# Moving the attention scores between the transposes and the value products in a fused transformer block

**Trace summary.** One profiled execution on the slowest core, in us unless ns is written; L12 is line 12 of the kernel. 1 busy time (PEld: TensorE's weight loads), 2 busy tenths in 40 slices (PEclk: granted clock), 3 DMA queues, 4 the chain that ended last, 5 costly groups with the idle time before them and its releaser, 6 DMA issues.

```text
span 908.7 us, 22600 instructions
## 1 busy us (share of the span) xinstructions
PE 776.4 (85%) x8722; PEld 630.1 (69%) x8722; DVE 591.2 (65%) x1692; ACT 600.9 (66%) x1656; POOL 215.0 (24%) x274
## 2 busy tenths in 40 slices
PE   5776888899988998899988998889988898889776
PEld 2454666677767786677766786677766786667676
DVE  5786744885667655785667756785657756442655
ACT  3475575787667765687568766688558876487533
POOL 3113021112411133112511132212421132100335
PEclk8968799999999999999999999999999999989988
DMA  9310110200221001200121011200131011200100
GB/s 320 133 36 19 60 54 12 77 2 25 66 68 45 25 25 65 89 3 24 42 89 48 2 48 65 89 1 25 36 94 48 1 43 36 88 2 1 40 26 23
DMA packets 32874, 45.27 MB, mean 50 GB/s; under 512 B 3337, under 2 KB 28177, under 8 KB 32545
## 3 DMA queue, kind: packets, MB, share of 16 engines
q1 hardware_dynamic: 29648, 37.53, 12.4%
q0 software_dynamic: 2304, 6.29, 2.3%
q10 hardware_dynamic: 816, 0.00, 0.0%
HBM read 32.52 MB, written 14.97 MB: 52 GB/s over the span
## 4 chain that ended last, share of the span: by engine, by line
PE 60%; DVE 12%; ACT 8%; issue 5%; DMA 2%; POOL 1%; DVEq 0%; POOLq 0%; ACTq 0%; SPq 0%
PE ps_units L1152 24%; PE ps_y L1290 10%; PE ps_units L1210 6%; PE ps_units L1396 4%; PE ps_units L1379 3%; PE ps_units L1215 3%; PE ps_scores L1336 3%; PE ps_turned L1352 2%; PE ps_scores L1327 2%; ACT hid L1016 2%; ACT probs L1049 1%; DVE late L1678 1%; DVE hid L1628 1%; DVE hn L1611 1%; DVE loT L1678 1%
## 5 line engine op out<-in xcount | busy, mean ns | idle before, releaser
L1061 ACT ACTIVATE probs<-probs,row_inv 128x192 f32<-128x192 f32 (+2 forms) x384 | 146.4, 452 | 135.9 <-DVE row_inv L1666 135.9
L1049 ACT ACTIVATE probs<-ps_scores,row_min 128x192 f32<-128x192 f32 (+2 forms) x384 | 160.0, 427 | 14.9 <-DVE row_min L1657 8.1
L1152 PE MATMUL ps_units<-xT,wqkv 128*128 128x512 f32 x384 | 103.9, 409 | 17.3 <-DVE loT L1678 8.0
L1152 PEld LDWEIGHTS ps_units<-xT,wqkv 128*128 128x128 f32 x384 | 70.0, 191 | 40.9 <-issue 12.3
L1290 PE MATMUL ps_y<-wprojT,hid_parts 128*128 128x256 f32 x720 | 98.1, 287 | 0.0
L1290 PEld LDWEIGHTS ps_y<-wprojT,hid_parts 128*128 128x128 f32 x720 | 91.2, 190 | 6.2 <-issue 4.6
L1152 PE MATMUL ps_units<-h_parts,wfcT 128*128 128x512 f32 x336 | 90.8, 405 | 4.9 <-DVE h_parts L1569 2.2
L1379 PE MATMUL ps_units<-probsT,v 64*64 64x128 f32 x1008 | 51.1, 289 | 37.7 <-ACT full L971 10.0
L1049 ACT ACTIVATION_READ_ACCUMULATOR probs<-ps_scores,row_min 128x1 f32 x384 | 78.4, 204 | 0.0
L1152 PEld LDWEIGHTS ps_units<-h_parts,wfcT 128*128 128x128 f32 x336 | 59.8, 191 | 19.1 <-issue 9.3
L1352 PEld LDWEIGHTS ps_turned<-ident,probs 64*128 64x128 f32 x1280 | 48.0, 140 | 33.5 <-issue 28.5
(11 more groups left out here) (212 smaller groups left out, 1681.7 us busy)
## 6 DMA issues: line engine op xcount, KB each, us to landing
xa<-in_L_attn_x SPq DMA_DIRECT2D x8, 512.0 KB, 4.2
normed_rows<-hn SPq DMA_DIRECT2D x8, 512.0 KB, 2.9
lx<-in_L_attn_x SPq DMA_DIRECT2D x8, 512.0 KB, 3.9
hn<-routed_out SPq DMA_DIRECT2D x7, 512.0 KB, 3.9
routed_out<-zero_rows SPq DMA_DIRECT2D x14, 256.0 KB, 4.2
out_x<-hid SPq DMA_DIRECT2D x12, 256.0 KB, 2.2
gates_ab<-mod_rows SPq DMA_DIRECT2D x16, 128.0 KB, 3.9
full<-mod_rows SPq DMA_DIRECT2D x7, 256.0 KB, 4.2
```

Of the source, the lines that this page charges most:

```text
L1049: ins = act.activation(probs[:, n % 2, a, probs_columns(s, part)], ps_scores[:, part, a * SEL + lo:a * SEL + hi], ACT.Exp, bias=row_min[:, ...
L1061: ins = act.activation(rows, rows, ACT.Identity, scale=row_inv[:, n % 2, part, a:a + 1])
L1152: ins = pe.matmul(ps, w(wi, k, w_cols), a(ai, k, a_cols), start=(n == 0), stop=(n == 3 * KD - 1))
```

**Old kernel.**

| what | before |
|---|---|
| median of 3 runs | 912.31 us (910.3 to 912.46) |
| profiled execution, its own time | 910.47 us |
| its span in the profile | 908.7 us |
| TensorE matmul busy | 776.4 us (85%) |
| VectorE busy | 591.2 us (65%) |
| ScalarE busy | 600.9 us (66%) |
| GpSimd busy | 215.0 us (24%) |

**Computes.**

```python
h = _layernorm(x, axis=-1) * (1 + ca) + sa
# light: windows of 64 queries against 192 keys, 8 heads of 64
sim = jnp.einsum('bhnid,bhnjd->bhnij', qw * scale, kk)
attn = jax.nn.softmax(sim, axis=-1)
lo = jnp.einsum('bhnij,bhnjd->bhnid', attn, vv)
light_out = lo.reshape(...) @ wo_l
# heavy: the 256 queries and 256 keys that two routers choose
hsim = jnp.einsum('bhid,bhjd->bhij', hq * scale, hk)
hattn = jax.nn.softmax(hsim, axis=-1)
ho = jnp.einsum('bhij,bhjd->bhid', hattn, hv)
x = x + ga * (light_out + heavy_out)
h = _layernorm(x, axis=-1) * (1 + cb) + sb
x = x + gb * spikes(square(relu(h @ W_fc.T)) @ W_proj.T)
```

**Change tried.** The tables of units, row stages and GpSimd steps by slot become one list of items for each phase, of which each engine takes its own. On TensorE the scores of the pair two ahead are issued in each phase between turn and attend; before, the scores of the pair one ahead opened the phase. The scores of pair 1 are issued once before the first phase. `SCORES_FIRST` names the phases in which the scores stand ahead of attend, and it names all 12 for the first, the middle and the last batches. Half units `Y0` and `Y1` are defined and not used.

```diff
+SCORES_FIRST = {
+    "loop": [0, 1, 2, 3, 4, 5, 6, 7, 8, 9, 10, 11],
+    "first": [0, 1, 2, 3, 4, 5, 6, 7, 8, 9, 10, 11],
+    "last": [0, 1, 2, 3, 4, 5, 6, 7, 8, 9, 10, 11],
 }
+def scores_first(k, first, last):
+
+    return k in SCORES_FIRST["first" if first else "last" if last else "loop"]
...
             def iteration(segment, b, first=False, last=False):
                 for k in range(DUOS):
                     n = DUOS * b + k
-                    if not (last and k + 1 >= DUOS):
-                        scores(segment, b, n + 1, duo_slots(k + 1, last))
-                    units = slot_units(2 * k, first, last) + slot_units(2 * k + 1, first, last)
-                    for u in units[BANKS if first and k == 0 else 0:]:
+                    for u in phase_units(k, first, last)[BANKS if first and k == 0 else 0:]:
                         unit(segment, b, u)
                     turn(n, duo_slots(k, last))
+                    more, before = not (last and k + 2 >= DUOS), scores_first(k, first, last)
+                    if more and before:
+                        scores(segment, b, n + 2, duo_slots(k + 2, last))
                     if not (first and k == 0):
                         attend(segment, b, n - 1, duo_slots(k - 1, last), ps_units)
+                    if more and not before:
+                        scores(segment, b, n + 2, duo_slots(k + 2, last))
...
             for i in range(BANKS):
-                unit("first", 0, slot_units(0, True, False)[i])
+                unit("first", 0, phase_units(0, True, False)[i])
+            scores("first", 0, 1, duo_slots(1, False))
```

Three of the twelve lists of a middle batch:

```diff
+PHASES = [
+    ["normalize", "copy_pT", "copy_out", "minimum", ("V", 3), "exp0", ("HT", 0), "exp1", ("K", 1), ("HT", 1),
+     "gather", "invert"],
...
+    ["normalize", "copy_pT", "copy_out", "minimum", ("K", 2), "exp0", "stats1b", "center_a", ("Q", 2), "exp1",
+     "center_b", "modulate", "rstd1", "invert"],
...
+    ["normalize", "copy_pT", "copy_out", "minimum", ("FD", 3), ("YA", 2), "exp0", ("SR", 1), "exp1",
+     ("FC", 4), ("IX", 0), "compare1a", ("FD", 4), ("YA", 3), ("FC", 5), ("ZT", 0), "norm_rows", "invert"],
```

More of the change, by code:

```diff
@@ L55 @@
 LAST_BEHIND = 3
-SLOT_UNITS = {
[24 rows of a table removed]
-}
[L88 to L189, removed]
@@ L190 @@
-FIRST_WEIGHTS = [u for units in FIRST_UNITS.values() for u in units if u[0] in ("WF", "WP")]
+LAST_ORDER = [*range(LIGHT // 2), *range(LIGHT, SLOTS)] + [p * T + m for m in range(T) for p in (2, 3)]
+TILE_HALVES = {"a": range(T // 2), "b": range(T // 2, T)}
+PHASES = [
+    ["normalize", "copy_pT", "copy_out", "minimum", ("V", 3), "exp0", ("HT", 0), "exp1", ("K", 1), ("HT", 1),
+     "gather", "invert"],
+    ["normalize", "copy_pT", "copy_out", "minimum", ("HO", 0), "exp0", ("HO", 1), "exp1", ("LO", 3),
+     "stats1a", "invert"],
+    ["normalize", "copy_pT", "copy_out", "minimum", ("K", 2), "exp0", "stats1b", "center_a", ("Q", 2), "exp1",
+     "center_b", "modulate", "rstd1", "invert"],
+    ["normalize", "copy_pT", "copy_out", "minimum", ("Q", 3), "exp0", "add", "stats3a", ("HV", 1), "exp1",
+     "stats3b", "rstd3", "invert"],
+    ["normalize", "copy_pT", "copy_out", "minimum", ("HV", 0), "exp0", ("K", 3), "exp1", "norm3", ("Z3", 0),
+     ("HK", 0), ("Z3", 1), "invert"],
+    ["normalize", "copy_pT", "copy_out", "minimum", ("FC", 0), "exp0", ("HQ", 0), "exp1", "stats2", "router0",
+     ("FD", 0), ("FC", 1), "router1", "rstd2", "invert"],
+    ["normalize", "copy_pT", "copy_out", "minimum", ("FD", 1), ("SR", 0), "exp0", ("FC", 2), "exp1",
+     ("YA", 0), "compare0a", "compare0b", ("HK", 1), ("FD", 2), ("YA", 1), ("FC", 3), "norm2", "spots0",
+     "invert"],
[10 rows of a table added]
+]
@@ new lines @@
+FIRST_PHASES = [
[7 rows of a table added]
+     "center_b", "rstd1", "invert"],
[14 rows of a table added]
+    ["normalize", "copy_pT", "copy_out", "minimum", ("NV", 0), "exp0", ("NV", 2), "exp1", "invert"],
+]
+LAST_PHASES = [
+    ["normalize", "copy_pT", "copy_out", "minimum", ("HT", 0), "exp0", ("HT", 1), "exp1", "gather", ("K", 1),
+     ("HQ", 0), "invert"],
+    ["normalize", "copy_pT", "copy_out", "minimum", ("V", 3), "exp0", ("HO", 0), "exp1", ("HO", 1), ("LO", 3),
+     "invert"],
[16 rows of a table added]
+     "invert"],
+    ["normalize", "copy_pT", "copy_out", "y11", "y12", "y13", "join", ("LX", 1), "y14", "add_half",
+     "stats_half", "y15"],
+]
@@ L193, with phase_items @@
+FIRST_WEIGHTS = [u for items in FIRST_PHASES for u in items if u[0] in ("WF", "WP")]
+SCORES_FIRST = {
+    "loop": [0, 1, 2, 3, 4, 5, 6, 7, 8, 9, 10, 11],
+    "first": [0, 1, 2, 3, 4, 5, 6, 7, 8, 9, 10, 11],
+    "last": [0, 1, 2, 3, 4, 5, 6, 7, 8, 9, 10, 11],
+}
+def scores_first(k, first, last):
+    return k in SCORES_FIRST["first" if first else "last" if last else "loop"]
 PROJECTED_AHEAD = [("NQ", 1), ("NV", 0), ("NV", 1), ("NV", 2)]
-def slot_units(slot, first, last):
-    return (FIRST_UNITS if first else LAST_UNITS if last else SLOT_UNITS).get(slot, [])
+def phase_items(k, first, last):
+    return (FIRST_PHASES if first else LAST_PHASES if last else PHASES)[k]
@@ L201, in slot_at, with phase_units @@
+def phase_units(k, first, last):
+    return [u for u in phase_items(k, first, last) if isinstance(u, tuple)]
 def slot_at(position, last):
@@ L211, in iteration_units @@
 def iteration_units(first, last):
-    return [u for s in range(SLOTS) for u in slot_units(s, first, last)]
+    return [u for k in range(DUOS) for u in phase_units(k, first, last)]
 SEGMENTS = {
@@ L226 @@
 }
-UNBANKED = ("FD", "YA")
+UNBANKED = ("FD", "YA", "Y0", "Y1")
 BANKED = {s: [u for u in units if u[0] not in UNBANKED] for s, units in SEGMENTS.items()}
@@ L881, in iteration @@
             def iteration(segment, b, first=False, last=False):
[L882 to L899, removed]
+                for k in range(DUOS):
+                    for u in phase_items(k, first, last):
+                        if isinstance(u, tuple):
+                            unit(segment, b, u)
+                        elif u in ("early0", "early1"):
+                            pick(segment, 0, int(u[-1]))
+                        elif u == "rstd1":
+                            rstd1(b + 1)
+                        elif u == "gather":
+                            spread(segment, b, b - 1)
+                        elif u == "rstd3":
+                            rstd3(b - 1)
+                        elif u == "tail_gather":
+                            spread(segment, b, b, "HX")
+                        elif u == "join":
+                            join_rows(b)
+                        elif u == "rstd2":
@@ L900, in iteration @@
                             rstd2(b + 1)
-                        if s == at["norm_rows"]:
+                        elif u == "norm_rows":
                             norm_rows(segment, b + 1)
[L903 to L907, removed]
+                        elif u in ("pick0", "pick1"):
+                            pick(segment, b + 1, int(u[-1]))
@@ L908, in iteration @@
+                if not first:
+                    final(pool, b - 1, 0)
                 if last:
@@ L1081, in iteration @@
                     n = DUOS * b + k
[L1082 to L1089, removed]
-                            unit(segment, b, u)
[L1091 to L1095, removed]
+                    for u in phase_items(k, first, last):
+                        if isinstance(u, tuple):
+                            unit(segment, b, u)
+                        elif u in ("weights0", "weights1"):
+                            routed_weights(int(u[-1]))
+                        elif u == "normalize":
+                            normalize(n, duo_slots(k, last))
+                        elif u == "copy_pT":
+                            copy_pT(n - 1, duo_slots(k - 1, last))
+                        elif u in ("exp0", "exp1"):
+                            exp_step(n + 1, int(u[-1]), duo_slots(k + 1, last)[int(u[-1])])
             def weights_high(k):
@@ L1159, in unit @@
                     project(segment, b, i)
+                elif kind in ("Y0", "Y1"):
+                    project(segment, b, i, int(kind[-1]))
                 if kind in UNBANKED:
@@ L1271, in unit, with project @@
                 ins.then_inc(full_bank, 1)
-            def project(segment, b, i):
+            def project(segment, b, i, half=None):
                 n = FT * (b - 1) + i
@@ L1279, in project @@
                     pe.wait_ge(y_free, 2 * b)
-                pe.wait_ge(hid_high, n + 1)
-                pe.wait_ge(*low_made_of(segment, b, i))
+                if half != 1:
+                    pe.wait_ge(hid_high, n + 1)
+                    pe.wait_ge(*low_made_of(segment, b, i))
                 if segment == "tail" and i >= FT:
@@ L1287, in project @@
                     return
-                for t in range(tokens.start // P, tokens.stop // P):
```

(100 more changed lines are left out.)

**Effect.** The kernel now needs 2.3% more time.

| what | before | after |
|---|---|---|
| median | 911.68 us (4 runs, 910.3 to 912.46) | 932.48 us (4 runs, 929.93 to 934.64) |
| ratio, 95% interval | | 1.0229 [1.0196, 1.0262] |
| span of the profiled execution | 908.7 us | 932.9 us |
| TensorE matmul busy | 776.4 us | 776.7 us |

The kernel became 20.8 us slower. In the profiled executions the span grew from 908.7 to 932.9 us. TensorE is busy as long as before (776.7 us against 776.4), at a mean granted clock of 0.972 against 0.969, so the time is new idle time on TensorE. The instructions of ScalarE, VectorE, GpSimd and the DMA queue stand in the same order in both traces; only TensorE's order differs.

What follows compares the result with a forecast made beforehand. TensorE was taken to set the time, busy 776.4 of 908.7 us. Scores 96 - 37 - 14 - 8 = +37 us, less some 10 us taken up by shrinking waits, left about +28 us: 939 us, range 917 to 958.

Steps and rivals of the forecast that it cites:

- That it would be slower: Whole kernel: 939 us, range 917 to 958; chance of slower 0.86, within 0.3% 0.05, faster 0.09.
- The scores would fill about 37 of the 50 us: At attend, which waits 50.0 us in all for the drains of the phase's units: scores run in about 37 us of it.
- The gap at the copy: Between attend and the next phase's first unit: 0.9 us stays, now empty, while the scores' 96.2 us cost their time elsewhere.
- two corrections of 14 and 8 us: Off the scores' 96: 14 us where a phase starts with a bank-free projection, 8 us where heavy scores outlasted the gap.
- The wait for the exponentials: Mid-phase, in a few phases: scores(n+2) wait for the second exponential, ScalarE's last work there; nothing more than a few us.
- Some 10 us would be taken up by waits that shrink: On TensorE: of the +37 us, some 10 us are absorbed by waits that shrink when TensorE comes later.
- The way to the other side: At the copy's gap: other work fills it more often, most of the 37 us come off, near 890 us; faster 0.09.

**Why the prediction was right in its outcome, and where its terms were off.**

The main cause of the slowdown is a gap that the scores used to fill. After the value products, the next unit can't write their banks until VectorE has copied them out. TensorE waits there about 0.9 us; before the change the scores ran in that time and, at eleven of the twelve boundaries of a middle batch, left at most 0.27 us of idle time. (A boundary is the place between one phase's value products and the first unit of the next phase; the phases of a batch count from 0 to 11.) Summed over the program, the idle time of the first unit behind the value products rose from 26.8 to 76.3 us. With the copy shortened to a quarter of the columns (0.69 to 0.29 us) the new order fell from 932.5 to 899.9 us and the old only from 911.7 to 893.9, so that 14.8 of the 20.8 us between them went with the copy.

- **That it would be slower, 939 us in a range of 917 to 958: right.** It took 932.5 us, 20.8 us more, where about 28 were forecast.
- **The scores would fill about 37 of the 50 us in which the value products wait: right, a little low.** That wait fell by 41.1 us, to 8.9.
- **The gap at the copy would be left empty: right in mechanism, too large in size.** The scores' whole time, 96 us, less two corrections of 14 and 8 us, was charged for it: 74 us. The units' idle time grew by 49.1. The step that failed is pricing the gap by the busy time of what had stood in it. At one boundary followed in both timelines the scores had lasted 0.84 us, but they had begun 0.2 us before the value products ended, and 0.26 us of the gap had been idle already, so it lost 0.92 - 0.26 = 0.66 us. In a middle batch nine of the twelve boundaries lost 0.57 to 0.87 us each. Two, ahead of projections that need no bank, lost nothing, and neither did the one after phase 2, where TensorE had already stood idle for 1.06 us before the change, behind the scores.
- **The wait for the exponentials, "nothing more than a few us": wrong in size.** The scores' waits grew by 16.0 us, 11.0 of them in phases 2, 3 and 5 of the middle batches. The order of ScalarE was known; there it puts an exponential behind a drain, and the lists showed that. Moving these exponentials ahead of the drains left the time at 931.1 us, a ratio to before of 1.0222 against 1.0229: in phase 2 the wait passed to the scores' own queries, in phase 5 to the value products, and only phase 3 became shorter, by 0.4 us. How much of the 16 us is a cost by itself stays open.
- **Some 10 us would be taken up by waits that shrink: not seen.** Apart from the value products' waits, which are counted above, the waits stayed as long: those of units elsewhere than at a boundary are 38.7 us before and 38.3 after. The changes of the units' (+49.1), the scores' (+16.0) and the value products' (-41.1) idle time add up to +24.0 us, and the profiled span grew by 24.2.
- **The way to the other side, that other work fills the gap at the copy often enough: not so.** It happens only where the next phase begins with a projection that needs no bank. After phases 6 and 8 of the middle batches TensorE goes on without idle time, and these are the only two phases that became shorter by more than 0.03 us, by 0.26 and 0.22; after the other ten the gap is 0.83 to 0.93 us. With the scores early only in phases 0, 5, 6 and 7 of the middle batches the kernel took 908.7 us (0.9975 [0.9949, 1.0001]), early in the other eight 928.5 us (1.0195 [1.015, 1.024]).

The errors worked against each other: the gap was set some 25 us too high, the waits of the scores more than 10 too low, and 10 us were taken off that no wait gave back. That the total came out some 7 us from the measured one is in part luck; the direction and the main cause are not.

What stays open is how the last 6.0 us between the orders with the short copy divide. The bare gap is still 0.52 us there, and the scores' waits are nearly unchanged: with the short copy in both, the new order has 28.9 us more idle time of units, 16.8 more of scores and 41.4 less of value products, +4.3 us, where the profiled spans differ by 5.8. The run with both the short copy and earlier exponentials took 895.7 us, between 893.9 and 899.9, with an interval that holds both.

**What to carry to other kernels.**

Before moving work into a wait, look at what it covers where it stands: here 41 us of waits were filled, and 49 us of bare copy and 16 us of new waits came up for it. Where one set of banks serves producer and next user, the time behind the last write is a slot for work that touches no bank, and such work is best left there unless something else can take its place: here the only phases that gained were two in which other work that needs no bank came next. Price a gap by its own length in the timeline less the idle time that it already shows, boundary by boundary over one batch, and not by the busy time of what fills it.

**What the runs showed of the hardware.**

The handing over around the copy stayed the same when the copy shrank. At the boundary shown, 0.92 us of idle TensorE less a copy of 0.69, and 0.52 less 0.29, both leave 0.23 us for the way from the value products' end to VectorE and from VectorE back to TensorE; over the ten boundaries of a middle batch that have such a gap it is 0.14 to 0.24 us with either copy. The end of the value products in the trace is a modelled one. The Trainium skill says so too, on its page "Perfetto Trace Analysis", section "Tensor Engine Instruction (MATMUL, LD_WEIGHTS)": that end is estimated from the instruction's size and an SBUF delay. No run here measures it apart, so the split of the 0.23 us between the two ways is not known.
